# Centring of input chunks moved from GpSimd to VectorE, with a shorter chain of stages per chunk

## The chip, the cores and the metric

The kernel runs as one program on the eight cores of one Trainium2 chip. Nothing is exchanged between cores: each core computes 128 of the 1024 query positions of every batch, and all keys and values. The metric is device time in microseconds (us) of the slowest core. Five engines work side by side, each through its own list of instructions in order: TensorE (PE, matrix products), VectorE (DVE), ScalarE (ACT), GpSimd (POOL) and SyncE (SP, which here only issues transfers). They wait for each other by semaphores.

## The reference

One block of a network on x of shape (8 batches, 1024 tokens, 512 features):

```python
x = x + attention(layernorm(x))      # 16 heads of 32, causal, in- and out-projection
x = x + ffn(layernorm(x))            # recurrence over the 8 batches (128 -> gates f, i, g), then tanh
def layernorm(x): return (x - mean(x)) / sqrt(var(x) + 1e-5)
```

The change concerns the first `layernorm`, of batches 2 to 7 (the third batch and on): `x - mean` is the centring, the multiplication by `1/sqrt(var + eps)` the scaling.

## The kernel before, in words

Every matrix is held as two 16-bit parts, a high part and a remainder, and a product of two matrices is three products of parts (`three_pass`, L812).

Attention runs through 32 groups (8 batches of 4 groups of 4 heads), and a group through 8 units, u = 0 to 7, one per 128 keys. In a unit TensorE makes scores (L949, mask L951), a piece of the key or value projection for later groups (L812) and the product of probabilities and values of three units earlier (L967). ScalarE makes exponentials (L1141 high part, L1144 full precision), GpSimd the remainder of the probabilities (L1344).

Row maxima for the next group are found during units 2 to 5: six products on TensorE (two of L916, four of L922), each reduced on VectorE (L1530 for the first two, L1534 for the four others). Two banks alternate, so the third product waits until VectorE has reduced the first. In unit 6 VectorE splits the maxima (`max_parts`, L1545 to L1547). At the end of unit 7 TensorE turns them (`max_rows`, L932), ScalarE copies the result beside the queries (L1127, tile `qs`), and only then may TensorE make the first scores of the next group (L949, 128 columns). Between L932 and these scores TensorE has one piece of the key projection, six products of L812. I call this place the group boundary.

A batch's input comes transposed, in four chunks e = 0 to 3 of 128 features by 1024 tokens, into tile `xt`, of which there are two places. A chunk goes through stages: load (SyncE, L607), `center` (before: GpSimd, L1327; it subtracts the mean, which lies in `moments`), `scale` (VectorE, L1484), `chunk_high` (ScalarE, L1092: the 16-bit high part, tile `xn`), `remainder` (GpSimd, L1337). Two batches ahead of their use, the stages are spread over the 32 units of a batch by a table: chunk e starts at unit 12, 14, 20 or 28 (the third batch: 19, 21, 27, 29), and `CHUNK_STAGES` gives how many units later each stage stands. So unit 15, 23 and 31 are last units (u = 7) of a group, 16 and 24 first ones. In a unit these stages stand ahead of VectorE's maxima and of ScalarE's copy L1127.

The second batch (`shared`) has a table of its own, and its chunks are divided between both engines. The order of instructions on each engine follows from one list of steps, `TIMELINE`, so moving a step moves it in every engine's list and in SyncE's queue. VectorE also has pieces of the later weights (L1594, later L1623), the low parts of keys and values (L1503, L1508), and the previous batch's tail (L1576 to L1587, L1561).

Of the kernel before, what the change touches and what calls it, by code (L numbers as in the profile page):

```python
# [32 lines left out]
EC = E // P  # L33
# [49 lines left out]

STATS_AT, MOMENTS_OUT_AT, MOMENTS_IN_AT, CHUNKS_AT = (-9, -8, -1, 0), 2, 6, (12, 14, 20, 28)
LOAD_FIRST_AT, LOAD_AFTER = (2, 4), 6
CHUNK_STAGES = ((0, "center"), (3, "scale"), (4, "chunk_high"), (5, "remainder"))

THIRD_STATS_AT, THIRD_LATER, THIRD_CHUNKS_AT = (6, 7, 11, 12), 10, (19, 21, 27, 29)

# [21 lines left out]
def normalisation():  # L111
# [3 lines left out]
    def put(unit, *step):  # L115
        at.setdefault(unit, []).append(step)

    for b in range(2, B):
# [7 lines left out]
        for e, first in enumerate(chunks):  # L126

            put(start + (LOAD_FIRST_AT[e] if e < 2 else chunks[e - 2] + LOAD_AFTER), "load_chunk", b, e)
            for after, stage in CHUNK_STAGES:
                put(start + first + after, stage, b, e)  # L130
# [254 lines left out]
def build(nc, a):  # L385
    with ExitStack() as ctx:
        ctx.enter_context(nc.allow_non_contiguous_dma(reason="means and scales of 8 tokens a partition"))

        def sb(name, shape, dt):
            return ctx.enter_context(nc.sbuf_tensor(name, shape, dt))  # L390

        def sem(name):
            return ctx.enter_context(nc.semaphore(name))

        def slots(name, count=2):
            return [sem(f"{name}{s}") for s in range(count)]

        def scratch(name, shape, dt):
# [48 lines left out]
        top, all_top, floor, scale, inv = (sb(name, [P, 5], F32) for name in  # L447
                                           ("top", "all_top", "floor", "w_scale", "w_inv"))
# [61 lines left out]
        xs_first_loaded, xt_first_loaded = slots("xs_first_loaded", TT // 2), slots("xt_first_loaded", EC)  # L510
# [3 lines left out]
        xt_loaded, centered, scaled = slots("xt_loaded"), sem("centered"), sem("scaled")  # L514
# [34 lines left out]
        def chunk_at(b, e):  # L549
            return xt_second[:, e - 2] if b == 1 and e >= 2 else xt_v[:, e % 2]  # L550
# [5 lines left out]
        def shared(b):  # L556

            return b == 1
# [681 lines left out]
        def _(pool):  # L1240
# [76 lines left out]
                nc.gpsimd.tensor_tensor(token_moments[:, 1], var_eps[:, :], power[:, :], ALU.pow).then_inc(moments_done, 1)  # L1317

            def center(b, e):
                if shared(b):  # L1320
                    if e % 2 == 0:
                        return
                    pool.wait_ge(xt_first_loaded[e], 16)
                else:
                    pool.wait_ge(xt_loaded[e % 2], 16 * ((b - 2) * EC // 2 + e // 2 + 1))
                pool.wait_ge(moments_loaded, 16 * b)
                nc.gpsimd.tensor_tensor(chunk_at(b, e), chunk_at(b, e), moments_v[:, 0], ALU.subtract).then_inc(centered, 1)  # L1327

# [24 lines left out]
            def output(b):  # L1353

                if b % 2:
# [6 lines left out]
                 "fill_probabilities": fill_probabilities, "fill_ones": fill_ones, "weight_low": weight_low,  # L1362
                 "shift_rows": shift_rows,
                 "token_moments": token_moments_, "center": center, "remainder": remainder, "scores": scores,
                 "ln2_stats": ln2_stats, "output": output})

        @block.vector
        def _(dve):
            links = [0]  # L1370

            def after(instruction):

                instruction.then_inc(own, 1)
                links[0] += 1
                dve.wait_ge(own, links[0])
# [93 lines left out]
                                               ALU.mult, ALU.subtract).then_inc(w_done, 1)  # L1470

            def center(b, e):
                if not shared(b) or e % 2:
                    return
                dve.wait_ge(xt_first_loaded[e], 16)
                dve.wait_ge(moments_loaded, 16 * b)
                after(nc.vector.tensor_tensor(chunk_at(b, e), chunk_at(b, e), moments_v[:, 0], ALU.subtract))

            def scale_chunk(b, e):
                if not shared(b):  # L1480
                    dve.wait_ge(centered, EC // 2 + (b - 2) * EC + e + 1)
                elif e % 2:
                    dve.wait_ge(centered, e // 2 + 1)
                nc.vector.tensor_tensor(chunk_at(b, e), chunk_at(b, e), moments_v[:, 1], ALU.mult).then_inc(scaled, 1)  # L1484

# [176 lines left out]
            def output(b):  # L1662
# [7 lines left out]
                if b == B - 1:  # L1670
# [3 lines left out]
                 "first_copy": first_copy, "token_stats": token_stats, "token_moments": token_moments_,  # L1674
                 "weight_tops": weight_tops, "weight_turn": weight_turn, "weight_split": weight_split, "weight_low": weight_low,
                 "center": center,
                 "scale": scale_chunk, "remainder": remainder, "queries_low": queries_low, "keys_low": keys_low,
                 "values_low": values_low,
                 "max_chunk": max_chunk, "max_parts": max_parts, "heads_norm": heads_norm, "heads_low": heads_low,
# [58 lines left out]
```

## Time and profile before

| | us |
|---|---|
| two timed runs | 839.53 and 830.70, median 835.12 |
| profiled execution | 844.4, span of the slowest core (4) 842.6 |
| spans of the eight cores | 817.4 to 842.6 |
| TensorE busy in the span | 757.5 (90%) |
| VectorE, ScalarE, GpSimd busy | 537.5, 459.9, 385.9 |
| granted TensorE clock, core 4 and core 1 | 0.942 and 0.976 |

The profiled execution lies 9.3 us over the median of the timed runs; on core 4 the granted clock was 0.76 to 0.87 in the stretches from 100 to 260 us, on core 1 0.95 to 1.00 there. After that both cores mostly show 1.00. Busy shares are averages over a start (to about 95 us), attention (to about 690 us) and the recurrence; the chunks of the batches in question are handled between 130 and 560 us.

### The profile page before, as it was taken

The page shows a single profiled execution, that of the slowest core. Times are in us where ns is not written, and L with a number is a line of the kernel's source. Part 1 is how long each engine was busy: PE and PEld are TensorE (multiplying, and loading weights), DVE is VectorE, ACT ScalarE, POOL GpSimd, SP SyncE. Part 2 cuts the span into 40 slices and gives each one's busy share as a digit, 9 for nine tenths or more (in the row PEclk, how much of TensorE's full clock was granted, in tenths as well). Part 3 has the DMA queues.
Part 4 walks back from the last instruction along what each step waited for, and adds up shares of the span by engine and source line. Part 5 has one row for each costly group of instructions (what it writes and reads, how often), then busy time and mean ns, then how long its engine had stood idle before and what let it go on. Part 6 is the DMA issues. An engine that isn't in the chain of part 4 may idle for free.

```text
span 842.6 us, 21101 instructions; the slowest of 8 cores (817.4 to 842.6 us)
## 1 busy us (share of the span) xinstructions
PE 757.5 (90%) x8242; PEld 475.6 (56%) x8242; DVE 537.5 (64%) x1252; ACT 459.9 (55%) x940; POOL 385.9 (46%) x374
## 2 busy tenths in 40 slices
PE   1678799999999999999998998999999989999992
PEld 0343355445556554555554564555555579999991
DVE  5786965884777588687857767565654435434447
ACT  4333554664656576666767766566775563332223
POOL 5515824772865576477557656572333330000002
PEclk9989788888889999999999999899999999999997
DMA  8626156655475656738665564545575340300002
GB/s 262 213 56 214 48 152 177 187 145 169 120 182 154 198 147 161 239 101 240 174 197 156 167 186 131 168 119 166 170 226 157 114 140 14 127 2 2 3 2 100
DMA packets 74658, 119.71 MB, mean 142 GB/s; under 512 B 26176, under 2 KB 37440, under 8 KB 72512
## 3 DMA queue, kind: packets, MB, share of 16 engines
q1 hardware_dynamic: 68800, 110.50, 44.7%
q10 hardware_dynamic: 5760, 7.87, 3.7%
q8 instruction: 66, 1.08, 0.5%
q14 instruction: 32, 0.26, 0.1%
HBM read 75.28 MB, written 14.74 MB: 107 GB/s over the span
## 4 chain that ended last, share of the span: by engine, by line
PE 67%; DVE 11%; issue 6%; DMA 5%; POOL 4%; SPq 4%; ACT 3%; ACTq 1%; DVEq 0%; POOLq 0%
PE ps L812 51%; PE ps L967 5%; PE ps L949 4%; PE ps L922 3%; PE ps L916 2%; POOL xt L1327 2%; SPq L689 2%; DVE xt L1484 1%; DMA xt<-in_x_t 1%; DMA moments_dram<-token_moments 1%; PE ps L823 1%; DVE kstage L1503 1%; POOL pt L1344 1%; DVE piece_parts L1623 1%; DMA v<-in_w_att 1%
## 5 line engine op out<-in xcount | busy, mean ns | idle before, releaser
L1344 POOL TENSOR_TENSOR pt<-p,pt 128x512 f16<-128x512 f32 (+7 forms) x256 | 203.4, 802 | 255.7 <-ACT p L1144 255.2
L812 PE MATMUL ps<-xn,w_in 128*128 128x512 f16 (+1 forms) x1152 | 226.5, 346 | 2.0 <-DVE xn L1424 1.8
L812 PE MATMUL ps<-w_in,xn 128*128 128x512 f16 x768 | 196.7, 397 | 0.1
L1141 ACT ACTIVATE pt<-ps,exp_scale 128x512 f16<-128x512 f32 (+7 forms) x256 | 128.1, 501 | 87.0 <-PE ps L951 81.9
L812 PEld LDWEIGHTS ps<-xn,w_in 128*128 128x128 f16 x1152 | 92.9, 102 | 81.8 <-issue 32.1
L1534 DVE CUSTOM_DVE_ANT_0 unmaxed<-ps,mask_q,mx_from 128x512 bf16<-128x512 f32 x128 | 93.8, 748 | 60.0 <-PE ps L922 57.9
L1144 ACT ACTIVATE p<-ps,exp_scale 128x512 f32<-128x512 f32 (+7 forms) x256 | 129.0, 504 | 2.4 <-POOL pt L1344 2.3
L967 PEld LDWEIGHTS ps<-v,pt 128*128 128x128 f16 x2048 | 95.1, 99 | 51.2 <-issue 18.6
L812 PEld LDWEIGHTS ps<-w_in,xn 128*128 128x128 f16 x768 | 75.1, 101 | 82.0 <-issue 26.1
L967 PE MATMUL ps<-v,pt 128*128 128x65 f16 x2048 | 107.3, 196 | 1.3 <-ACT o_raw L1163 1.1
L949 PE MATMUL ps<-qs,ks 128*128 128x128 f16 (+7 forms) x1024 | 80.0, 199 | 6.8 <-ACT qs L1127 5.3
L1121 ACT ACTIVATE v<-ps 128x512 f16<-128x512 f32 x64 | 39.2, 613 | 85.2 <-PE ps L812 38.2
L1212 ACT ACTIVATE xs<-ps,gate_bias,gate_scale 128x128 f32<-128x128 f32 x96 | 36.9, 453 | 79.7 <-PE ps L812 79.7
L1503 DVE TENSOR_TENSOR kstage<-ps,kstage 128x512 f16<-128x512 f32 x64 | 43.8, 685 | 49.5 <-ACT kstage L1108 49.5
L812 PE MATMUL ps<-v,xn 128*128 128x128 f16 x1152 | 68.4, 219 | 0.0
L812 PE MATMUL ps<-kstage,w_in 128*128 128x128 f16 x1152 | 68.2, 219 | 0.0
L1530 DVE CUSTOM_DVE_ANT_0 unmaxed<-ps,mask_q 128x512 bf16<-128x512 f32 x64 | 43.3, 686 | 37.5 <-PE ps L916 37.4
L949 PEld LDWEIGHTS ps<-qs,ks 128*128 128x128 f16 x1024 | 53.7, 99 | 22.0 <-ACT qs L1127 16.4
L812 PEld LDWEIGHTS ps<-kstage,w_in 128*128 128x128 f16 x1152 | 65.4, 98 | 0.5
L812 PEld LDWEIGHTS ps<-v,xn 128*128 128x128 f16 x1152 | 65.3, 98 | 0.0
L922 PE MATMUL ps<-ks,qs 96*128 96x512 f16 x128 | 50.5, 399 | 16.2 <-DVE mx_late L1530 13.8
L1327 POOL TENSOR_TENSOR xt<-xt,moments 128x1024 f32<-128x1024 f32 x25 | 59.8, 2393 | 9.1 <-DMA xt<-in_x_t 6.4
(141 smaller groups left out, 944.0 us busy)
## 6 DMA issues: line engine op xcount, KB each, us to landing
ks<-kstage SPq DMA_DIRECT2D x264, 64.0 KB, 2.3
piece<-in_w_ff SPq DMA_DIRECT2D x64, 256.0 KB, 5.0
xt<-in_x_t SPq DMA_DIRECT2D x26, 512.0 KB, 5.1
xs<-in_x_nat SPq DMA_DIRECT2D x24, 512.0 KB, 5.7
ff_dram<-piece_parts SPq DMA_DIRECT2D x32, 256.0 KB, 4.2
ks<-kstage ACTq DMA_DIRECT2D x120, 64.0 KB, 2.3
moments<-moments_dram SPq DMA_DIRECT2D x7, 1024.0 KB, 8.0
pt<-in_x_nat SPq DMA_DIRECT2D x8, 512.0 KB, 8.6
```

Source lines behind the costliest of these rows:

```text
L812: last = nc.tensor.matmul(out, lhs(x, e), rhs(y, e), start=start and e == 0 and k == 0, stop=stop and e == EC - 1 and k == len(PASSES) - 1 ...
L922: nc.tensor.matmul(ps[:, MAXB + count % 2, :], qs[0:3 * D, b % 2, g, h, :], ks_v[0:3 * D, n % K_SLOTS, h, 0:HALF], start=True, stop=True). ...
L949: nc.tensor.matmul(bank[:, h, 0:NQ - u * OWN], ks_v[:, n % K_SLOTS, h, u * P:(u + 1) * P], qs[:, b % 2, g, h, u * OWN:NQ], start=h == 0, s ...
L967: last = nc.tensor.matmul(bank[:, h], pt_v[:, u, l, h, :], v_v[:, b % 2, u, g * HG + h, :], start=(u, h, l) == (0, 0, 0), stop=(u, h, l) = ...
L1121: nc.scalar.activation(v_v[:, b % 2, t, :, 0:D], work(use).rearrange("p (h d) -> p h d", h=H), ACT.Copy).then_inc(v_high, 1)
L1141: nc.scalar.activation(pt_v[:, u, 0, :, u * OWN:NQ], bank, ACT.Exp, scale=exp_scale[:, 0:1])
L1144: nc.scalar.activation(p32[:, count % 2, :, 0:columns], bank, ACT.Exp, scale=exp_scale[:, 0:1]).then_inc(exp_done, 1)
L1327: nc.gpsimd.tensor_tensor(chunk_at(b, e), chunk_at(b, e), moments_v[:, 0], ALU.subtract).then_inc(centered, 1)
L1344: nc.gpsimd.tensor_tensor(pt_v[:, u, 1, :, u * OWN:NQ], p32[:, count % 2, :, 0:NQ - u * OWN], pt_v[:, u, 0, :, u * OWN:NQ], ALU.subtract). ...
L1503: nc.vector.tensor_tensor(kstage_v[:, 1, cols], work(USE["keys", n, half]), kstage_v[:, 0, cols], ALU.subtract).then_inc(k_done, 1)
L1530: nc.vector.tensor_tensor_reduce(unmaxed[:, count % 2], ps[:, MAXB + count % 2, :], mask_q[:, HALF:T], -1.0 / SHIFT_ROW, -MASKED, ALU.add, ...
L1534: nc.vector.tensor_tensor_reduce(unmaxed[:, count % 2], ps[:, MAXB + count % 2, :], mask_q[:, 0:HALF], -1.0 / SHIFT_ROW, mx_from[:, h:h + ...
```

## The change

`center` of all chunks from the third batch on goes from GpSimd's list to VectorE's, with an added wait for the load and for the means on VectorE, and a wait of VectorE for its own result (`after`). VectorE no longer waits for GpSimd ahead of `scale`. The table of stages becomes: center one unit later than before, scale one unit earlier, high part one earlier, remainder one earlier.

```diff
-CHUNK_STAGES = ((0, "center"), (3, "scale"), (4, "chunk_high"), (5, "remainder"))
+CHUNK_STAGES = ((1, "center"), (2, "scale"), (3, "chunk_high"), (4, "remainder"))
 # gpsimd
             def center(b, e):
-                if shared(b):
-                    if e % 2 == 0:
-                        return
-                    pool.wait_ge(xt_first_loaded[e], 16)
-                else:
-                    pool.wait_ge(xt_loaded[e % 2], 16 * ((b - 2) * EC // 2 + e // 2 + 1))
+                if not shared(b) or e % 2 == 0:
+                    return
+                pool.wait_ge(xt_first_loaded[e], 16)
 # vector
             def center(b, e):
-                if not shared(b) or e % 2:
-                    return
-                dve.wait_ge(xt_first_loaded[e], 16)
+                if shared(b):
+                    if e % 2:
+                        return
+                    dve.wait_ge(xt_first_loaded[e], 16)
+                else:
+                    dve.wait_ge(xt_loaded[e % 2], 16 * ((b - 2) * EC // 2 + e // 2 + 1))
                 dve.wait_ge(moments_loaded, 16 * b)
                 after(nc.vector.tensor_tensor(chunk_at(b, e), chunk_at(b, e), moments_v[:, 0], ALU.subtract))
             def scale_chunk(b, e):
-                if not shared(b):
-                    dve.wait_ge(centered, EC // 2 + (b - 2) * EC + e + 1)
-                elif e % 2:
+                if shared(b) and e % 2:
                     dve.wait_ge(centered, e // 2 + 1)
```

ScalarE's list around the group boundary after unit 15 of batch 6. Before (L1127 copies the turned maxima to `qs`, L1092 makes a chunk's high part):

```order
L1203 ACTIVATE piece_parts<-piece,ff_scale 128x512
L1141 ACTIVATE pt<-ps,exp_scale 128x4x16
L1144 ACTIVATE p<-ps,exp_scale 128x4x16
L1127 ACTIVATE qs<-ps 32x512
L1141 ACTIVATE pt<-ps,exp_scale 128x512
L1144 ACTIVATE p<-ps,exp_scale 128x512
L1092 ACTIVATE xn<-xt 128x1024
```

The same place of the changed kernel:

```order
L1203 ACTIVATE piece_parts<-piece,ff_scale 128x512
L1141 ACTIVATE pt<-ps,exp_scale 128x4x16
L1144 ACTIVATE p<-ps,exp_scale 128x4x16
L1092 ACTIVATE xn<-xt 128x1024
L1127 ACTIVATE qs<-ps 32x512
L1141 ACTIVATE pt<-ps,exp_scale 128x512
L1144 ACTIVATE p<-ps,exp_scale 128x512
```

The high part now stands ahead of the copy to `qs`, where it stood behind the next group's first exponentials. The same holds after units 23 and 31 of batches 3 to 7; in the third batch it is the other way round (it stood at u = 7 and now stands at u = 6).

VectorE's list in units 13 to 15 of batch 6, before (L1484 is the scaling, L1545 to L1547 the split of the maxima):

```order
L1534 ISA unmaxed,mxall<-ps,mask_q,mx_from 128x512
L1534 ISA mxall 128x1
L1508 TENSOR_TENSOR v<-ps,v 128x16x32
L1576 SCALAR_TENSOR_TENSOR x<-ps,y_scale,x_own 128x512
L1545 TENSOR_REDUCE ps<-mxall 128x4
L1546 TENSOR_REDUCE mparts<-mxall 128x4
L1547 TENSOR_TENSOR mparts<-ps,mparts 128x4
L1581 BN_STATS stats<-x 128x6
L1582 BN_AGGR mean_var<-stats 128x2
L1484 TENSOR_TENSOR xt<-xt,moments 128x1024
L1508 TENSOR_TENSOR v<-ps,v 128x16x32
L1587 TENSOR_SCALAR normed<-x,mean_var,rstd 128x512
```

And changed (line numbers are two or three lower; L1477 is the centring, L1482 the scaling, L1532 a maximum):

```order
L1477 TENSOR_TENSOR xt<-xt,moments 128x1024
L1532 ISA unmaxed,mxall<-ps,mask_q,mx_from 128x512
L1532 ISA mxall 128x1
L1506 TENSOR_TENSOR v<-ps,v 128x16x32
L1574 SCALAR_TENSOR_TENSOR x<-ps,y_scale,x_own 128x512
L1543 TENSOR_REDUCE ps<-mxall 128x4
L1544 TENSOR_REDUCE mparts<-mxall 128x4
L1545 TENSOR_TENSOR mparts<-ps,mparts 128x4
L1482 TENSOR_TENSOR xt<-xt,moments 128x1024
L1579 BN_STATS stats<-x 128x6
L1580 BN_AGGR mean_var<-stats 128x2
L1477 TENSOR_TENSOR xt<-xt,moments 128x1024
```

A centring now stands ahead of the last maximum of unit 13, the scaling right behind the split of the maxima, and the next chunk's centring ahead of the tail's normalisation. TensorE's and SyncE's lists are unchanged.

## Rows read from the trace of the kernel before

**Rows 1.** The page: span, then busy time and share of two engines.
```profile
span 842.6 us, 21101 instructions; the slowest of 8 cores (817.4 to 842.6 us)
PE 757.5 (90%) x8242; PEld 475.6 (56%) x8242; DVE 537.5 (64%) x1252; ACT 459.9 (55%) x940; POOL 385.9 (46%) x374
```
**Rows 2.** Waits of TensorE, 95 to 640 us: who for whom, total us, times, longest.
```profile
PE ps L922 <- DVE mx_late L1530: 13.8, 6, 3.8
PE ps L949 <- ACT qs L1127: 4.6, 5, 2.2
```
**Rows 3.** The same waits of another core, core 1.
```profile
PE ps L922 <- DVE mx_late L1530: 14.7, 6, 5.4
PE ps L812 <- POOL xn L1337: 0.5, 1, 0.5
```
**Rows 4.** Stretches of 20 us: busy time of each engine, then clock, DMA share, GB/s.
```profile
440.00:460.00 20.00, 17.56 (x174) 9.51 (x172) 14.63 (x27) 14.42 (x30) 15.02 (x12) 1.00 0.48 135
460.00:480.00 20.00, 18.28 (x168) 9.86 (x169) 16.65 (x34) 13.31 (x28) 13.68 (x14) 0.91 0.63 180
520.00:540.00 20.00, 16.22 (x143) 8.82 (x141) 14.91 (x28) 11.56 (x24) 14.15 (x12) 0.83 0.58 168
```
**Rows 5.** The line of the scaling: ns shortest/median/longest, first and last start.
```profile
L1484 DVE TENSOR_TENSOR xt<-xt,moments x26: 1208/1554/3244, 82.8 to 554.1; 128x1024 f32<-128x1024 f32 x26
```
**Rows 6.** Groups of instructions by shape: busy us, mean ns, idle before.
```profile
L1327 POOL TENSOR_TENSOR xt<-xt,moments 128x1024 f32<-128x1024 f32 x25 | 59.8, 2393 | 9.1 <-DMA xt<-in_x_t 6.4 <-DMA moments<-moments_dram 2.7
L1337 POOL TENSOR_TENSOR xn<-xt,xn 128x1024 f16<-128x1024 f32 x25 | 55.9, 2237 | 0.0
L1092 ACT ACTIVATE xn<-xt 128x1024 f16<-128x1024 f32 x26 | 27.6, 1062 | 7.5 <-DVE xt L1484 7.5
```
**Rows 7.** Timeline of a boundary in the third batch: start, duration, [idle before].
```profile
151.62 0.24 PE L932 MATMUL ps<-ident,mparts 128*32 128x128 f16 x1
152.58 1.06 ACT L1092 ACTIVATE xn<-xt 128x1024 f16<-128x1024 f32 x1 [0.52 <-DVE xt L1484]
153.66 0.59 ACT L1127 ACTIVATE qs<-ps 32x512 f16<-32x512 f32 x1
154.31 0.43 PE L949 MATMUL ps<-qs,ks 128*128 128x128 f16 x4 [0.76 <-ACT qs L1127]
```
**Rows 8.** Timeline of a boundary without a high part, batch 7.
```profile
540.10 0.32 ACT L1144 ACTIVATE p<-ps,exp_scale 128x64 f32<-128x64 f32 x1
540.44 0.59 ACT L1127 ACTIVATE qs<-ps 32x512 f16<-32x512 f32 x1
541.08 0.40 PE L949 MATMUL ps<-qs,ks 128*128 128x128 f16 x4
```
**Rows 9.** Timeline, batch 6, units 12 to 19.
```profile
435.29 0.75 DVE L1534 CUSTOM_DVE_ANT_0 unmaxed<-ps,mask_q,mx_from 128x512 bf16<-128x512 f32 x1 [0.76 <-PE ps L922]
438.64 2.36 POOL L1327 TENSOR_TENSOR xt<-xt,moments 128x1024 f32<-128x1024 f32 x1
439.46 2.62 DVE L1484 TENSOR_TENSOR xt<-xt,moments 128x1024 f32<-128x1024 f32 x1
441.14 0.40 PE L949 MATMUL ps<-qs,ks 128*128 128x128 f16 x4
448.61 0.68 DVE L1530 CUSTOM_DVE_ANT_0 unmaxed<-ps,mask_q 128x512 bf16<-128x512 f32 x1
449.35 0.39 PE L922 MATMUL ps<-ks,qs 96*128 96x512 f16 x1 [1.68 <-DVE mx_late L1530]
```
**Rows 10.** Timeline, batch 6, the boundary after unit 23.
```profile
452.66 0.62 SPq L607 DMA_DIRECT2D xt<-in_x_t  x1
457.71 2.35 POOL L1327 TENSOR_TENSOR xt<-xt,moments 128x1024 f32<-128x1024 f32 x1 [2.71 <-DMA xt<-in_x_t]
461.58 0.40 PE L949 MATMUL ps<-qs,ks 128*128 128x128 f16 x4 [2.21 <-ACT qs L1127]
```
**Rows 11.** TensorE's timeline, batch 7, unit 19.
```profile
528.13 0.61 PE L922 MATMUL ps<-ks,qs 96*128 96x512 f16 x1 [3.78 <-DVE mx_late L1530]
```

## The prediction

> **What bounds the kernel now.** I read the busy times first: TensorE is busy for 90% of the span, VectorE for 64% [rows 1]. During attention TensorE is nearly always at work, so the change can only remove waits of TensorE or add some, and the next view is the list of those waits [rows 2]. Two matter in the units where chunks are handled. One is L922, the third product of a group's row maxima, which waits for VectorE's first maximum: 13.8 us in 6 waits, of which 3.8 us fall at 99 us, ahead of these chunks, so 10.0 us in 5 waits concern us. The other is L949, a group's first scores, waiting for ScalarE's copy to `qs`: 4.6 us in 5. Core 1, whose clock was hardly reduced, shows as much of the first, 14.7 us [rows 3]. The end of a chunk's chain, the remainder, is waited for just once, for 0.5 us on core 1 [rows 3]: a shorter chain as such buys next to nothing. What counts is where the stages stand in the lists of VectorE and ScalarE.
>
> **What the change costs and brings, part by part.** Batches 2 to 7 have four chunks each, so 24 centrings move.
>
> *GpSimd* loses 24 x 2.39 = 57 us [rows 6]. TensorE hardly waits for GpSimd itself. What comes back is one wait: in batch 6 the third chunk's load landed late, GpSimd stood 2.71 us in its centring with the remainders of probabilities behind it, ScalarE came late to its copy, and TensorE waited 2.21 us [rows 10]. Gain at least 0, at most these 2.2 us; I take them all.
>
> *VectorE* gains 24 operations of the same form as the scaling. Alone one takes 1.21 us; the longest scaling took 3.24 us [rows 5]. The difference is GpSimd: in batch 6 a scaling that ran beside a centring took 2.62 us [rows 9], 1.41 more than alone. The centring had 1.54 us left when the scaling began (438.64 + 2.36 - 439.46), so VectorE stood still for about as long. The Trainium skill ("SBUF — State Buffer", section "SBUF: two separate sides") states that an operation of VectorE with two inputs in SBUF and one of GpSimd exclude each other for the whole instruction; these rows agree. By that rule alone the time in which either holds the other out falls by 24 x (2.35 - 1.21) = 27 us, and one would expect a faster kernel. The rows say that the place matters more.
>
> *The window before the first maximum* (chunks 0 and 1, units 13 to 18). In batch 6 VectorE finishes the fourth of the six maxima at 436.04 us and starts the next group's first one at 448.61 [rows 9]: 12.6 us in which the timeline shows hardly a gap, and TensorE then waits 1.68 us for it. The change puts two centrings into this window, 2 x 1.21 = 2.42 us. The collision of 1.41 us between scaling and centring goes. So the least shift is 2.42 - 1.41 = +1.0 us. Only gaps that the centrings could fill would make it less. The most: the first remainder (2.24 us [rows 6]) is a unit earlier and now meets VectorE inside the window, where before it fell mostly behind it: 1.0 + 2.2 = +3.2 us. I take +2.0, nearer to neither end, since three of the five windows hold two more VectorE operations of the kind that GpSimd holds up (L1623). Five windows (batches 3 to 7): 5 x 2.0 = +10 us; bounds 4 x 1.0 - 2.1 = 1.9 us (batch 7 waits 3.78 us [rows 11], by other collisions, and may come down to batch 6's 1.68) and 5 x 3.2 = 16 us.
>
> *The group boundary.* `chunk_high` of chunks 0, 2 and 3 now stands at u = 7 just ahead of ScalarE's copy to `qs`. The trace has this order in the third batch, and there TensorE waits: the high part takes 1.06 us, the copy follows at once, and the first scores come 0.76 us late [rows 7]. At a boundary without it the copy ends at 541.03 and the scores start at 541.08 [rows 8]: ScalarE has no slack, since it came straight from its exponentials. So a high part there costs between 0.76 us (some slack, as in the third batch) and its whole 1.06 us. The boundary after unit 15 lies inside the window above and is counted there. Those after units 23 and 31 are 2 x 5 = 10: four in batches 3 and 4, where ScalarE has no L1203 ahead of it, at 0.76, and six at 1.06: 3.0 + 6.4 = +9.4 us; bounds 10 x 0.4 = 4 (as if half were hidden) and 10.6. From this goes the wait behind GpSimd, 2.2. In the third batch, which has two such boundaries, the high parts leave u = 7 for u = 6, and waits of 2 x 0.76 us go; since ScalarE still does them ahead of the copy, I take two thirds, -1.0, between 0 and -1.5. At chunk 2 VectorE may itself stand waiting for the load; the load stands behind pieces that VectorE finishes in the window above, so TensorE and VectorE shift against it and I take 0 here (the price is with the rivals).
>
> *The clock.* The stretch from 520 to 540 us, in which TensorE waited 3.78 us, shows a granted clock of 0.83 [rows 4, 11]; 460 to 480 us shows 0.91, with the wait of 2.21 us in it [rows 4, 10]; 440 to 460 us shows 1.00, with the wait of 1.68 us [rows 4, 9]. 
>
> *Sum:* 10 + 9.4 - 2.2 - 1.0 + 2 = +18.2 us. Against its own 844.4 us the profiled execution would become 862.6. That execution lies 9.3 us over the median of the two timed runs, with a clock reduced from 100 to 260 us that has nothing to do with the change; so I put the sum on the median: 835.1 + 18.2 = 853.3.
>
> **The rivals.**
>
> *Faster: GpSimd was the brake.* VectorE no longer stands beside a 2.35 us centring, the ln2 steps on GpSimd come up to 2.4 us earlier, and the window before the first maximum gets shorter than 12.6 us. If all waits of the chunk units went, 10.0 + 4.6 us [rows 2] and the lost clock of 3.4 + 1.8 us [rows 4] come back: 835 - 20 = 815. Half of it: 825. For it speaks the 2.62 us scaling; against it that VectorE's own added work in a window exceeds the collision that goes. It decides if the window shrinks by more than the 1 us that each boundary loses. The Trainium skill ("Perfetto Trace Analysis", section "Optimizing GPSIMD Operations") advises other engines where possible, GpSimd being slower in general; by that rule this rival wins.
>
> *No difference.* The later start of the first scores gives VectorE time, so the wait at L922 shrinks by what the boundary loses, and ScalarE's high part at u = 7 finds slack in batches 3 and 4. Then only the six dear boundaries (6.4) less the wait that goes (2.2) remain: 835 + 4 = 839. For it: the waits at L922 are there to shrink, 10.0 us.
>
> *Much slower: VectorE stands still for a load.* The third chunk's load landed 2.71 us after GpSimd came to it [rows 10]. On VectorE the centring of chunk 2 stands ahead of the last maximum and of the split that the boundary needs, so in batches 4 to 7 TensorE would wait for load, centring, maximum, split, scaling and high part in a row, some 2.7 us more each: 853.3 + 11 = 864.
>
> **From these the numbers.** Chances: the sum above 0.50, no difference 0.25, faster 0.12, much slower 0.13. The time is that of the likeliest, 853. Its own range, from the bounds: 1.9 + 4 - 2.2 - 1.5 - 1.8 = +0.4 at the least and 16 + 10.6 + 5 = +32 at the most (no wait gone, no gain in the third batch); few terms stand at their ends together, so +8 to +27, 843 to 862. With the other cases, 833 to 867 leaves out the larger part of the faster rival and the ends of the slow ones. 2% is 16.7 us, about what a measurement of this kernel can tell from no change: over 851.8 or under 818.4. Of the sum's case 0.28 lies above and 0.22 within, the much slower one above (0.13), the no-difference case within (0.25), half of the faster rival within (0.06). So slower 0.41, within 0.53, faster 0.06.
>
> **What would show each step.** In the changed profile: L949 waits for `qs` at most boundaries after units 15, 23 and 31, 0.7 to 1.5 us each, with L1092 just ahead of the copy on ScalarE, and none of it in the third batch. L922 waits for VectorE's first maximum 2 to 4 us in batches 4 to 6, and the stretch from fourth maximum to first one exceeds 12.6 us. GpSimd is busy for some 57 us less, VectorE for 13 to 29 us more. If VectorE's total grows by less than 10 us, collisions weighed more than I think and the faster rival gains. If the centring of chunk 2 shows idle time ahead of it for the load on VectorE, the much slower rival is at work. The prediction is wrong if TensorE's waits in the units of the chunks sum to less than the 14.6 us of now.

## The result and the profile after

The changed kernel took 861.28 us (median of 11 runs, 851.77 to 864.33), the kernel before 842.21 (10 runs, 830.70 to 848.02): a ratio of 1.027, 95% interval 1.019 to 1.035. It is slower, as the interval lies clear of 1; whether by more than 2% the interval leaves open. Where the cores of one die ran at a lower granted clock (down to 0.81), a run took up to 926 us; the ratios leave such runs out and the medians do not, so 861.28 by 842.21 is 1.023 and not 1.027, and the median of e4 below, 861.9, would be 853.3 without them. The prediction said 853, with 833 to 867 as its range. Its chances put a difference within 2% (0.53) ahead of slower (0.41), though its number lies 2.2% over its base.

The page of the changed kernel, span and busy times, to be read against [rows 1]:

```profile
span 858.2 us, 21106 instructions; the slowest of 8 cores (842.9 to 858.2 us)
PE 756.6 (88%) x8242; PEld 474.2 (55%) x8242; DVE 572.1 (67%) x1276; ACT 463.9 (54%) x940; POOL 335.9 (39%) x350
```

GpSimd is busy for 50 us less (57 were forecast), VectorE for 34.6 us more, and TensorE's busy time is what it was: what is new is waiting. The profiled execution took 860.2 us.

Which core is slowest depends on the granted clock, so I compare cores of like clock. Core 1 is a good pair: clock 0.976 in the profile before and 0.975 after, span 817.4 and then 842.9, +25.5 us. Its waits of TensorE, 95 to 660 us (who for whom, total us, times, longest), first three more of the kernel before, to be read with [rows 3], then those of the changed kernel:

```profile
PE ps L949 <- ACT qs L1127: 3.8, 5, 1.2
PE ps L922 <- DVE mxall L1534: 3.1, 5, 1.7
PE ps L932 <- DVE mparts L1547: 0.4, 1, 0.4
```

```profile
PE ps L949 <- ACT qs L1127: 16.5, 15, 1.1
PE ps L922 <- DVE mx_late L1528: 14.2, 9, 3.9
PE ps L922 <- DVE mxall L1532: 9.3, 6, 4.6
PE ps L932 <- DVE mparts L1545: 5.3, 11, 0.9
```

L949, the wait for the copy to `qs`, went from 3.8 us in 5 waits to 16.5 in 15: one at each boundary after units 15, 23 and 31 of batches 3 to 7, and none in the third batch. The wait for the first maximum (`mx_late`) is as large as it was.

One such boundary, on core 7, batch 6, after unit 15 (start, duration, [idle before it and who ended that]):

```profile
446.66 1.22 DVE L1477 TENSOR_TENSOR xt<-xt,moments 128x1024 f32<-128x1024 f32 x1
450.10 0.16 DVE L1545 TENSOR_TENSOR mparts<-ps,mparts 128x4 f16<-128x4 f32 x1
450.18 1.22 DVE L1482 TENSOR_TENSOR xt<-xt,moments 128x1024 f32<-128x1024 f32 x1
450.41 0.22 PE L932 MATMUL ps<-ident,mparts 128*32 128x128 f16 x1 [0.28 <-DVE mparts L1545]
451.43 1.06 ACT L1092 ACTIVATE xn<-xt 128x1024 f16<-128x1024 f32 x1 [0.27 <-DVE xt L1482]
452.51 0.59 ACT L1127 ACTIVATE qs<-ps 32x512 f16<-32x512 f32 x1
453.16 0.40 PE L949 MATMUL ps<-qs,ks 128*128 128x128 f16 x4 [1.13 <-ACT qs L1127]
456.24 3.11 POOL L1334 TENSOR_TENSOR xn<-xt,xn 128x1024 f16<-128x1024 f32 x1
457.88 2.02 DVE L1559 TENSOR_TENSOR parts<-normed,parts 128x512 f16<-128x512 f32 x1
461.25 0.68 DVE L1528 CUSTOM_DVE_ANT_0 unmaxed<-ps,mask_q 128x512 bf16<-128x512 f32 x1
462.00 0.61 PE L922 MATMUL ps<-ks,qs 96*128 96x512 f16 x1 [2.30 <-DVE mx_late L1528]
```

It reads from top to bottom as one chain. The centring (446.66) stands ahead of the last maximum, so the split (450.10) is 0.28 us late for L932. The scaling comes behind the split, the high part (451.43) behind the scaling, and the copy (452.51) behind the high part: TensorE stands 1.13 us. Below, the remainder on GpSimd (456.24) takes 3.11 us, where its mean before was 2.24 [rows 6], and `parts` on VectorE beside it takes 2.02, where it took 0.67 before (core 4, batch 6). From the end of the fifth of the six maxima (446.74) to the first one of the next group (461.25) it is 14.5 us, where it was 12.6 between the same two [rows 9]; the prediction calls that fifth maximum the fourth.

### The profile page after: what moved, and what is told of

Its sections match the earlier page's. It is cut to its first block, busy times and chain, and to the rows that moved or that the text cites. A ratio compares the mean times of both kernels' runs of the same rounds, so it can differ in the third digit from the quotient of the medians.

```text
span 858.2 us, 21106 instructions; the slowest of 8 cores (842.9 to 858.2 us)
## 1 busy us (share of the span) xinstructions
PE 756.6 (88%) x8242; PEld 474.2 (55%) x8242; DVE 572.1 (67%) x1276; ACT 463.9 (54%) x940; POOL 335.9 (39%) x350
## 4 chain that ended last, share of the span: by engine, by line
PE 56%; DVE 19%; DMA 9%; issue 7%; ACT 3%; SPq 3%; POOL 1%; ACTq 0%; DVEq 0%; POOLq 0%
PE ps L812 44%; PE ps L967 4%; DMA xt<-in_x_t 3%; PE ps L949 3%; DVE xt L1482 3%; PE ps L922 2%; DVE xt L1477 2%; DMA moments_dram<-token_moments 2%; DMA moments<-moments_dram 2%; PE ps L916 1%; DVE stats L1389 1%; SPq L680 1%; DVE kstage L1501 1%; DVE parts L1559 1%; DVE v L1506 1%
## 5 line engine op out<-in xcount | busy, mean ns | idle before, releaser
L812 PE MATMUL ps<-xn,w_in 128*128 128x512 f16 (+1 forms) x1152 | 222.2, 341 | 2.0 <-DVE xn L1421 1.8
L812 PE MATMUL ps<-w_in,xn 128*128 128x512 f16 x768 | 199.1, 401 | 0.0
L812 PEld LDWEIGHTS ps<-xn,w_in 128*128 128x128 f16 x1152 | 92.0, 102 | 80.1 <-issue 28.5
L1532 DVE CUSTOM_DVE_ANT_0 unmaxed<-ps,mask_q,mx_from 128x512 bf16<-128x512 f32 x128 | 94.6, 749 | 55.7 <-PE ps L922 53.5
L812 PEld LDWEIGHTS ps<-w_in,xn 128*128 128x128 f16 x768 | 75.7, 101 | 83.4 <-issue 34.5
L949 PE MATMUL ps<-qs,ks 128*128 128x128 f16 (+7 forms) x1024 | 79.2, 197 | 17.8 <-ACT qs L1127 16.9
L949 PEld LDWEIGHTS ps<-qs,ks 128*128 128x128 f16 x1024 | 52.8, 98 | 33.9 <-ACT qs L1127 29.5
L812 PE MATMUL ps<-v,xn 128*128 128x128 f16 x1152 | 68.4, 219 | 0.0
L812 PE MATMUL ps<-kstage,w_in 128*128 128x128 f16 x1152 | 68.2, 219 | 0.0
L922 PE MATMUL ps<-ks,qs 96*128 96x512 f16 x128 | 50.3, 398 | 18.4 <-DVE mx_late L1528 14.9
L812 PEld LDWEIGHTS ps<-kstage,w_in 128*128 128x128 f16 x1152 | 65.4, 98 | 0.5
L812 PEld LDWEIGHTS ps<-v,xn 128*128 128x128 f16 x1152 | 65.3, 98 | 0.0
L1334 POOL TENSOR_TENSOR xn<-xt,xn 128x1024 f16<-128x1024 f32 x25 | 61.0, 2442 | 0.0
```

The lines of the kernel that those rows point to most:

```text
L812: last = nc.tensor.matmul(out, lhs(x, e), rhs(y, e), start=start and e == 0 and k == 0, stop=stop and e == EC - 1 and k == len(PASSES) - 1 ...
L922: nc.tensor.matmul(ps[:, MAXB + count % 2, :], qs[0:3 * D, b % 2, g, h, :], ks_v[0:3 * D, n % K_SLOTS, h, 0:HALF], start=True, stop=True). ...
L949: nc.tensor.matmul(bank[:, h, 0:NQ - u * OWN], ks_v[:, n % K_SLOTS, h, u * P:(u + 1) * P], qs[:, b % 2, g, h, u * OWN:NQ], start=h == 0, s ...
L1334: nc.gpsimd.tensor_tensor(xn_v[:, b % 2, 1, e], chunk_at(b, e), xn_v[:, b % 2, 0, e], ALU.subtract).then_inc(xn_done, 1)
L1532: nc.vector.tensor_tensor_reduce(unmaxed[:, count % 2], ps[:, MAXB + count % 2, :], mask_q[:, 0:HALF], -1.0 / SHIFT_ROW, mx_from[:, h:h + ...
```

## The experiments

**Theories.** *Place*: the cost sits where the table puts the stages (high part ahead of the copy, centring ahead of the last maximum, two chunks in the window before the first maximum). *Load*: 24 more operations on VectorE cost it wherever they stand. *Standing still*: VectorE waits for the chunks' loads, and all that stands behind in its list waits too.

The time of a run is that of its slowest core, and most cores ran at a mean granted clock of either 0.96 and more or about 0.94, changing from run to run; so the table has, beside the median, the median span of all cores of either band (number of cores in brackets; cores outside both bands are left out, in e7 20 of 48). The time of the kernel before in the same series was 844.0 us for e1 to e4, 829.8 for e5 to e8 and for e12, 830.4 for e9 to e11. By the upper band it was 822.0 to 823.0 in all four, so the bands can be compared across series. For e1 to e4 no ratio is on record.

| kernel | us | ratio to before (95%) | band of 0.96 and more | band of 0.925 to 0.95 |
|---|---|---|---|---|
| before | | 1 | 822.8 (392) | 838.5 (44) |
| changed | 861.3 | 1.027 (1.019 to 1.035) | 845.9 (64) | 856.4 (40) |
| e1 VectorE, old table | 869.9 | | 848.7 (19) | 863.2 (22) |
| e2 GpSimd, new table | 858.4 | | 840.4 (23) | 848.9 (20) |
| e3 high part behind the copy | 850.5 | | 833.7 (22) | 844.9 (22) |
| e4 and centring behind the split | 861.9 | | 837.8 (20) | 848.1 (24) |
| e5 e3, third batch on GpSimd | 838.2 | 1.009 (1.006 to 1.013) | 831.2 (40) | |
| e6 changed, loads sooner | 847.1 | 1.022 (1.019 to 1.025) | 841.2 (40) | |
| e7 e3, chunks at 8 and 10 | 857.9 | 1.034 (1.031 to 1.038) | 847.6 (26) | |
| e8 before, chunks at 8 and 10 | 848.3 | 1.023 (1.020 to 1.026) | 838.9 (43) | |
| e9 e3, chunks at 10 and 18 | 833.1 | 1.003 (1.000 to 1.006) | 823.5 (96) | |
| e10 before, chunks at 10 and 18 | 820.6 | 0.987 (0.984 to 0.989) | 815.0 (44) | |
| e11 e9, third batch on GpSimd | 825.3 | 0.994 (0.992 to 0.997) | 817.8 (96) | |
| e12 e10, scaling sooner | 819.6 | 0.988 (0.985 to 0.990) | 813.3 (48) | |

### The two halves of the change, each alone

**e1**, the changed kernel with the old table:

```diff
-CHUNK_STAGES = ((1, "center"), (2, "scale"), (3, "chunk_high"), (4, "remainder"))
+CHUNK_STAGES = ((0, "center"), (3, "scale"), (4, "chunk_high"), (5, "remainder"))
```

> VectorE centres as in the changed kernel, but every stage keeps the unit it had before (0, 3, 4, 5). Place theory (the cost sits where the table puts the stages): the waits of TensorE at L949 fall from 16 us to under 6, since the high part is behind the copy to qs again; the split of the maxima has nothing of a chunk ahead of it at u = 7, so the L932 wait of 5 to 8 us goes back under 2; the third batch's loads are waited for on VectorE longer than now (centring a unit earlier). Time 846 to 853, ratio to before 1.005 to 1.013. Load theory (24 more operations on VectorE cost it wherever they stand): as the changed kernel, 858 to 864, ratio 1.02 to 1.03. Standing-still theory (VectorE waiting for chunk loads is the price): the loads are needed a unit, about 5 us, earlier, so L1477 waits 15 us and more for xt and the time is 860 to 870.

Measured: 869.9 us, the slowest of all. On core 1 L949 waits 0.9 us in 2, as the place theory said of it, but L922 waits 26.3 us for `mxall`. The line of the centring (idle before it: us, times), and one case:

```profile
  DMA xt<-in_x_t: 24.0, 6
467.49 1.23 DVE L1477 TENSOR_TENSOR xt<-xt,moments 128x1024 f32<-128x1024 f32 x1 [5.75 <-DMA xt<-in_x_t]
469.57 0.61 PE L922 MATMUL ps<-ks,qs 96*128 96x512 f16 x1 [5.59 <-DVE mxall L1532]
```

VectorE stands 5.75 us for a load, and TensorE 5.59 us for the maximum behind it. So the standing-still theory holds for this kernel: centring on VectorE cannot stay in the unit that it had on GpSimd. Centring a unit later was the part of the table that the move needed.

**e2**, the kernel before with late stages as in the change:

```diff
-CHUNK_STAGES = ((0, "center"), (3, "scale"), (4, "chunk_high"), (5, "remainder"))
+CHUNK_STAGES = ((0, "center"), (2, "scale"), (3, "chunk_high"), (4, "remainder"))
```

> GpSimd centres as before (at unit 0 of a chunk), but scaling, high part and remainder are one unit earlier as in the changed kernel (2, 3, 4): the table alone. Place theory: the high part stands ahead of the copy to qs, so L949 waits 1.1 us at each of 15 boundaries, 14 to 17 us against 3 to 5; less the waits that fit behind it, 850 to 858, ratio 1.01 to 1.02. Load theory: VectorE has no operation more than before, so 840 to 845, ratio 1.00.

Measured: 858.4 us, 18 and 10 us over the kernel before by band, with not one operation more on VectorE: the load theory's 840 to 845 falls. On core 1 L949 waits 26.1 us in 15, more than I expected. At a third chunk (batch 6, core 1) the chain has a stage more:

```profile
454.84 2.36 POOL L1327 TENSOR_TENSOR xt<-xt,moments 128x1024 f32<-128x1024 f32 x1 [2.52 <-DMA xt<-in_x_t]
457.23 1.55 DVE L1484 TENSOR_TENSOR xt<-xt,moments 128x1024 f32<-128x1024 f32 x1 [2.87 <-POOL xt L1327]
458.82 1.06 ACT L1092 ACTIVATE xn<-xt 128x1024 f16<-128x1024 f32 x1 [0.77 <-DVE xt L1484]
459.90 0.59 ACT L1127 ACTIVATE qs<-ps 32x512 f16<-32x512 f32 x1
460.54 0.61 PE L949 MATMUL ps<-qs,ks 128*128 128x128 f16 x4 [2.94 <-ACT qs L1127]
```

A late load now reaches TensorE through GpSimd, VectorE and ScalarE. With the old table the units between the stages took it up.

Together with e1 this splits the loss, by the upper band: the new table alone costs 17.6 us, VectorE's centring alone 25.9, and both together 23.1. With the new table the engine adds 5.5 us; the two costs do not add up.

### Undoing the places

**e3**, the changed kernel with the late stages of batches 3 to 7 a unit later (excerpt):

```diff
-            for after, stage in CHUNK_STAGES:
+            for after, stage in (CHUNK_STAGES if b == 2 else LATER_STAGES):
+LATER_STAGES = ((1, "center"), (2, "scale"), (4, "chunk_high"), (5, "remainder"))
```

> The changed kernel with one thing undone in batches 3 to 7: the high part and the remainder stand one unit later (4, 5), as before, while centring and scaling stay on VectorE at 1 and 2; the third batch is as in the changed kernel. Place theory: the 15 waits of 1.1 us at L949 go, L949 falls from 16 us to under 4; L932 (5 to 8 us) and the third batch's waits (6 us) stay. 845 to 851, 12 to 15 us under the changed kernel. Load theory: the waits move to L922 instead, 857 to 863.

Measured: 850.5 us, 12.2 and 11.5 us under the changed kernel by band. On core 4 L949 waits 0.2 us in all; in the changed kernel it was 16.5 on this core too:

```profile
PE ps L922 <- DVE mx_late L1528: 17.7, 7, 3.7
PE ps L922 <- DVE mxall L1532: 7.1, 6, 2.8
PE ps L932 <- DVE mparts L1545: 3.7, 8, 0.9
PE ps L949 <- ACT qs L1127: 0.2, 1, 0.2
```

The wait at the window's end in batch 6, same core:

```profile
442.56 0.61 PE L922 MATMUL ps<-ks,qs 96*128 96x512 f16 x1 [3.66 <-DVE mx_late L1528]
```

Half the loss is the place of the high part (and of the remainder, which moved with it). Part of it came back elsewhere: the first maximum is now waited for 3.66 us in each of batches 5 to 7, where the changed kernel had 2.30 and, just ahead, 1.13 at the boundary.

**e4**, e3 with centring and scaling a unit later too (excerpt):

```diff
+LATER_STAGES = ((2, "center"), (3, "scale"), (4, "chunk_high"), (5, "remainder"))
```

> As the run before, and centring and scaling of batches 3 to 7 also stand one unit later (2, 3, 4, 5): centring at u = 6 behind the split of the maxima, for chunks 0, 2 and 3. Place theory: L949 under 4 us and L932 under 2 us besides; left are the window before the first maximum (L922 about 2.3 us a batch) and the third batch's loads: 841 to 848. Load theory: 857 to 863. Standing-still theory: the load has a unit more, so L1477 waits for xt in the third batch alone.

Measured: 861.9 us, by band 3 to 4 us over e3 instead of under it. Of the waits at L949 nothing is left and of those at L932 1.3 us, as expected, but on core 4 the first maximum is waited for 24.9 us, 7 more than in e3. Moving both stages carried the second chunk's scaling into the last unit before the first maximum. I had looked at the wait that goes, not at what the stage is moved ahead of.

**e5**, e3 with the third batch back on GpSimd (excerpt; VectorE's side changes to match, and `LATER_STAGES` is that of e3):

```diff
 # gpsimd, center
-                if not shared(b) or e % 2 == 0:
+                if b > 2 or shared(b) and e % 2 == 0:
-CHUNK_STAGES = ((1, "center"), (2, "scale"), (3, "chunk_high"), (4, "remainder"))
+CHUNK_STAGES = ((0, "center"), (3, "scale"), (4, "chunk_high"), (5, "remainder"))
```

> As e3 (high part and remainder of batches 3 to 7 a unit later, VectorE centring), and the third batch back on GpSimd with its old table. Place theory: VectorE no longer stands for the third batch's loads and means, so the waits at L922 between 120 and 170 us (1.5 to 6 us a core in e3) go and two waits of 0.8 us at L949 come; cores with a granted clock of 0.96 and more should come from e3's 834 to about 829, those at 0.925 to 0.95 from 845 to about 841. Standing-still rival as the main price: to within 2 us of the kernel before, 822 and 838. Load theory (any centring on VectorE costs): no change against e3, 834 and 845.

Measured: 838.2 us, 2.5 us under e3 in the upper band, half of what I expected. On core 1 the waits at L922 between 130 and 170 us are gone, and two at L949 came, 2.15 us at 148 us and 0.48 us at 165 us, where I had expected 0.8 each.

**e6**, the changed kernel, loads one unit sooner:

```diff
-LOAD_FIRST_AT, LOAD_AFTER = (2, 4), 6
+LOAD_FIRST_AT, LOAD_AFTER = (2, 4), 5
```

> The changed kernel with the loads of chunks 2 and 3 one unit earlier (5 units behind the chunk whose place they take, in place of 6), which the earlier remainder allows. Standing-still theory: VectorE's waits for xt at L1477 (5 to 7 us) go, L932 waits over 1 us go, time 853 to 857 (by clock level 840 and 851 against 846 and 856). Place theory: VectorE's waits shrink as well, but L949 keeps 15 waits and 16 us and the window before the first maximum its 2.3 us in batches 5 to 7; 857 to 861, by clock level 843 to 846 and 854 to 856.

Measured: 847.1 us, 4.7 us under the changed kernel in the upper band. On core 1 VectorE's centring waits 0.7 us for `xt` where it waited 6.8, and among TensorE's waits are:

```profile
PE ps L949 <- ACT qs L1127: 16.3, 15, 1.1
PE ps L922 <- DVE mxall L1532: 5.2, 6, 1.7
PE ps L932 <- DVE mparts L1545: 3.2, 8, 0.9
```

So VectorE's standing still for loads costs the changed kernel about 5 of its 23 us; L949 is untouched. The 847.1 lies under both expectations because the kernel before took 829.8 in this series; by band, 841.2 lies nearer to the standing-still theory (840) than to the other (843 to 846).

### The window before the first maximum

**e7** and **e8**: chunks 0 and 1 of batches 3 to 7 out of the window, in e3 and in the kernel before (here and below the line is cut at its start):

```diff
-2, 6, (12, 14, 20, 28)
+2, 6, (8, 10, 20, 28)
```

> As e3, and in batches 3 to 7 chunks 0 and 1 start at units 8 and 10 in place of 12 and 14: their centring and scaling leave the window before the first maximum in which VectorE also has the previous batch's last step. Place theory: the 3.66 us waits at L922 in batches 5 to 7 fall under 1 us, L922 for the first maximum from 15 to 19 us to 4 to 8 us, the clock with it; by clock level 824 and 834 against e3's 834 and 845, that is 832 to 840 for the whole chip, at or below the kernel before. Load theory: VectorE has the same operations, so the wait only moves to the window of units 9 to 10, 845 to 852.

> The kernel before (GpSimd centring, its own table) with the same move: chunks 0 and 1 of batches 3 to 7 start at units 8 and 10. Place theory: the window loses two scalings and a collision, so the 1.7 to 3.8 us waits at L922 go: 828 to 836 against 842, by clock level 814 and 830 against 822 and 838. If the window's wait has nothing to do with the chunks (the tail alone is late): 840 to 845. Against e7 it tells what centring on VectorE is worth once it stands in a good place: equal within 3 us by the place theory, e7 10 us worse by the load theory.

Measured: 857.9 and 848.3 us, worse than their models by 14 and 16 us in the upper band. Every range that I had given failed, for a reason that I had not looked at: the means had not landed. The centring of e7 on core 1 (idle before it, then one case), and that of e8 on GpSimd, core 1 too:

```profile
  DMA moments<-moments_dram: 38.3, 7
431.73 1.45 DVE L1477 TENSOR_TENSOR xt<-xt,moments 128x1024 f32<-128x1024 f32 x1 [5.52 <-DMA moments<-moments_dram]
342.49 2.36 POOL L1327 TENSOR_TENSOR xt<-xt,moments 128x1024 f32<-128x1024 f32 x1 [2.92 <-DMA moments<-moments_dram]
344.89 2.04 DVE L1484 TENSOR_TENSOR xt<-xt,moments 128x1024 f32<-128x1024 f32 x1 [1.52 <-POOL xt L1327]
```

That tells nothing of the window itself, so I tried later units, by which the means should have landed.

**e9** and **e10**: the same with units 10 and 18; **e11**: e9 with the third batch as in e5.

```diff
-2, 6, (12, 14, 20, 28)
+2, 6, (10, 18, 20, 28)
```

> As e3, and chunks 0 and 1 of batches 3 to 7 start at units 10 and 18 in place of 12 and 14: centring at 11 and 19, scaling at 12 and 20, so the window before the first maximum (units 13 to 18) holds none of the four operations, and the centring at 11 comes two units later than the one of e7 that stood 5.5 us for the means. Place theory: the 3.66 us waits at L922 in batches 5 to 7 fall under 1 us, L1477 waits for nothing in batches 3 to 7; by clock level 822 to 826 and 836 to 839 against e3's 834 and 845, ratio to before 1.00. Load theory: the four operations cost it wherever they stand, 834 and 845 again, ratio 1.01 to 1.015.

> The kernel before with the same starts, units 10 and 18 (GpSimd centring at 10 and 18, VectorE scaling at 13 and 21). Place theory: the window before the first maximum loses a scaling and its collision, so the waits of 1.7 to 3.8 us at L922 in batches 5 to 7 go; GpSimd may still meet the means late at unit 10 (up to 1 us, in none of TensorE's waits): 2 to 8 us under the kernel before, ratio 0.990 to 0.998. If the centring on GpSimd is the better place as such, it stays 5 us and more below e9.

> As e9, with the third batch centred by GpSimd with its old table (as e5). Place theory: e5 took 2.5 us off e3 on cores of a granted clock of 0.96 and more, so 2 to 3 us under e9, ratio to before 0.995 to 1.000. Load theory: as e5, ratio 1.009.

Measured: e9 takes 10.2 us off e3 in the upper band, e10 7.8 us off the kernel before, and e11 5.7 off e9. On core 1 of e9 the only wait for the first maximum that is left is the one at 99 us, ahead of these chunks:

```profile
PE ps L922 <- DVE mxall L1532: 11.9, 12, 4.9
PE ps L812 <- DVE kstage L1501: 8.0, 7, 2.1
PE ps L922 <- DVE mx_late L1528: 4.2, 1, 4.2
```

So the window is the second large place, and it was a cost of the kernel before as well. The load theory, 834 for e9, falls: the same operations, elsewhere, cost 10 us less. VectorE still waits 4.7 us for a load in e9's third batch; in batches 3 to 7, where I had expected no wait, core 1 has none for a load and one of 0.82 us for the means. e10 falls below its expected ratio (0.990 to 0.998) and e11 below its own (0.995 to 1.000): the third batch, 2.5 us in e5, is worth 5.7 here. And e10 stays 8.5 us under e9 in the upper band, more than the 5 that I had set as the sign of GpSimd being the better place; e11 shows that 5.7 of them are the third batch.

What centring on VectorE is worth in a good place: e11 and e10 differ in the engine of batches 3 to 7 and the table of stages, and e11 is 4.7 us slower (2.8 in the upper band). So a part of the loss is left with the window empty. In e11 the window is as empty, but on core 1 TensorE waits 8.3 us for `kstage` (3.6 in e10), which stands behind a centring on VectorE. The largest case:

```profile
409.40 1.22 DVE L1477 TENSOR_TENSOR xt<-xt,moments 128x1024 f32<-128x1024 f32 x1 [1.00 <-DMA moments<-moments_dram]
411.69 0.69 DVE L1501 TENSOR_TENSOR kstage<-ps,kstage 128x512 f16<-128x512 f32 x1
412.43 2.76 PE L812 MATMUL ps<-w_o,turned 128*128 128x512 f16 x12 [2.28 <-DVE kstage L1501]
```

I have not separated the engine from the table there. The Trainium skill ("Perfetto Trace Analysis", section "Optimizing GPSIMD Operations") advises to use other engines than GpSimd where possible; in this pair the kernel that does so is the slower one.

**e12**, e10 with the scaling a unit sooner and the third batch's chunks, but for the last, a unit later:

```diff
-CHUNK_STAGES = ((0, "center"), (3, "scale"), (4, "chunk_high"), (5, "remainder"))
+CHUNK_STAGES = ((0, "center"), (2, "scale"), (4, "chunk_high"), (5, "remainder"))
-(19, 21, 27, 29)
+(20, 22, 28, 29)
```

> As e10 (GpSimd centring, starts at units 10 and 18), with two more moves. The scaling stands two units behind the centring in place of three: in e10 the scaling of chunk 1 at unit 21 ran beside the centring of chunk 2, took 3.15 us and stood ahead of the last maximum, which TensorE waited 1.43 us for at L932, five times. And the third batch starts at units 20, 22, 28, 29 in place of 19, 21, 27, 29, so that its high parts leave the unit of the copy to qs, where TensorE waited 2.26 us at 148 us. Place theory: the five waits of 1.43 and the one of 2.26 us go, 5 to 9 us under e10, 811 to 816, ratio to before 0.977 to 0.983. If the collision only moves with the scaling: 817 to 822, ratio 0.984 to 0.990.

Measured: 819.6 us, 1 us under e10 (1.7 in the upper band) where the place theory said 5 to 9; it is the second case that I had set, 817 to 822. The five waits of 1.43 us at L932 are gone. Others came, as on core 1, where the third batch's load was late:

```profile
165.37 2.34 POOL L1327 TENSOR_TENSOR xt<-xt,moments 128x1024 f32<-128x1024 f32 x1 [3.69 <-DMA xt<-in_x_t]
167.75 1.43 DVE L1484 TENSOR_TENSOR xt<-xt,moments 128x1024 f32<-128x1024 f32 x1 [4.98 <-POOL xt L1327]
```

TensorE then waits 1.80 us at 175 us for the first maximum. e10 and e12 beat both kernels, by 1.2 to 1.3% against the kernel before: less than 2%, with intervals clear of 1.

## Why the prediction was right or wrong

Term by term, on core 1, from the waits of its two traces:

| step | forecast, us | core 1, us |
|---|---|---|
| window before the first maximum, five | +10 | +8.2 |
| boundaries after units 23 and 31, ten | +9.4 | +10.9 |
| wait behind GpSimd | -2.2 | -2.1 |
| third batch | -1.0 | +5.4 |
| L932 at those ten boundaries | no term | +2.5 |
| clock | +2 | -1.8 |
| sum | +18.2 | +23.1 of +25.5 |

- **The window** was right in kind. In it are five waits of 1.13 us at L949, 2.8 us at L932 and 9.5 us at the first maximum, where 0.4 at L932 and 9.4 at the first maximum stood before. Batches 5 and 6 show the +2.0 each (0.28 + 1.13 + 2.30 against 1.67), batches 3 and 4 +2.2. Batch 7 gained a little: 0.38 and 3.79 became 0.48, 1.13 and 2.31. The 2 to 4 us that the prediction looked for at the first maximum in batches 4 to 6 are there in 5 and 6 alone; batch 4 has 1.30. e9 shows that the chunks are what makes the window late. The faster rival needed the window to shrink; it grew to 14.5 us (core 7, batch 6).
- **The boundaries** were right in what stands ahead of what, and e3 shows it by taking the waits away. But the price was not the high part less ScalarE's slack, as I had it: I took 0.76 us in batches 3 and 4 for want of L1203, and three of the four waits there are 1.13, more than the whole 1.06 of a high part; the ten together pass the upper bound of 10.6. What I had left out is the scaling: it stands right behind the split, and at most of these boundaries ScalarE itself stands for it, so its slack counts for nothing. Batch 3, after unit 23, core 1:

```profile
226.43 1.06 ACT L1092 ACTIVATE xn<-xt 128x1024 f16<-128x1024 f32 x1 [0.80 <-DVE xt L1482]
```

  Where ScalarE does not stand (after unit 31 of batches 5 to 7), the wait is 1.09.
- **The third batch** is the step that failed. I saw the two waits at `qs` leave (0.60 and 0.48 us on core 1, gone) and gave no price to VectorE's two new waits. The centring of that batch, then TensorE behind it, core 1:

```profile
138.00 1.23 DVE L1477 TENSOR_TENSOR xt<-xt,moments 128x1024 f32<-128x1024 f32 x1 [1.72 <-DMA moments<-moments_dram]
158.39 1.56 DVE L1477 TENSOR_TENSOR xt<-xt,moments 128x1024 f32<-128x1024 f32 x1 [4.13 <-DMA xt<-in_x_t]
140.08 0.39 PE L922 MATMUL ps<-ks,qs 96*128 96x512 f16 x1 [1.84 <-DVE mxall L1532]
160.80 0.61 PE L922 MATMUL ps<-ks,qs 96*128 96x512 f16 x1 [4.62 <-DVE mxall L1532]
```

  Means and loads are what I had set to 0 on VectorE. On core 7, where the clock was reduced just there, only 1.05 us is left of it. The same undoing gives 2.5 us in e5 and 5.7 in e11, so the price of the whole step depends on the rest of the kernel.
- **The rival of the standing load** is partly true beside the forecast. In the later batches it strikes now and then: 4.06 us at L932 on core 0 in batch 7, behind a centring that stood 4.60 us, and 1.30 and 2.37 us on core 7. I had made it a case of its own at +11; e6 prices it at about 5, the third batch included.
- **The clock** went the other way. The stretches of core 4 that answer to [rows 4] (us, busy time of each engine, then the clock):

```profile
440.00:460.00 20.00, 16.30 (x152) 8.58 (x150) 17.18 (x30) 13.16 (x24) 12.91 (x11) 0.91 0.46 130
520.00:540.00 20.00, 16.28 (x164) 9.03 (x165) 16.17 (x26) 14.21 (x29) 13.60 (x13) 1.00 0.49 139
```

  520 to 540 us has as much busy TensorE as before, 16.3 us of 20, and shows 1.00, not 0.83; the stretch with the last third of batch 6's window shows 0.91, where it was 1.00. On core 1 the loss from 95 to 640 us (each stretch of 5 us times what its clock lacks to 1) fell from 8.6 to 6.8 us, although 160 to 180 us, with the third batch's wait of 4.62 us ahead of it, now shows 0.85 where it was 1.00. I had counted the waits of a window as one.
- **VectorE's work** grew by 34.6 us, above the 13 to 29 forecast. The collisions with GpSimd did not end with the centring: GpSimd's remainder went from a mean of 2.24 us to 2.44 and met pieces and `parts` on VectorE (the 2.02 us above). The Trainium skill's rule of exclusion between the two engines ("SBUF — State Buffer", section "SBUF: two separate sides"; it holds for VectorE with two inputs in SBUF against a GpSimd operation that reads SBUF) fits these two rows.
- **The base** is why 853 and not 861. The sum was 18.2; the medians differ by 19.1. I set it on the median of two runs, 835.1, since the profile showed a clock reduced from 100 to 260 us. More runs put the kernel before at 842.2, and the profiled time plus the sum, 862.6, came nearer. No step of the prediction could tell which base the runs would show: in the series of e5 to e12 the kernel before took 829.8 to 830.4, with nearly every core at 0.96 and more.

So on this core the steps were 6.4, 2.5 and 1.5 us too low (third batch, L932, boundaries) and 3.8 and 1.8 too high (clock, window), and the sum 4.9 too low. By the medians, where the slowest core counts, it was off by 0.9; that is luck, as errors of up to 6.4 us cancel in it. What stays open: how the last 2.4 us of core 1 are made up, and how e11's 4.7 us over e10 divide between engine and table.

## What to carry to other kernels

Before a step moves to another engine's list, look at what stands behind it there. A wait for a load that an idle engine takes in costs the full wait on the engine that feeds the critical one, and an operation of 1 us ahead of a short copy costs 1 us each time. A long chain with units to spare between its stages is a cover for late loads; shortening a chain that nobody waits for gives that cover away. And when a wait stands in a window that holds two steps, move one of them before moving work between engines: that gave 1.3% here, and the engine change gave nothing.

## What was not expected of the hardware

A wait in two pieces can leave the clock alone where the same wait in one does not. Batch 7's 3.79 us at L922 (core 1, before) came with a granted clock of 0.96 from 480 to 560 us; as 1.13 and 2.31 us, some 9 us apart, they came with 1.00. On core 4 the wait of 3.78 us [rows 11] stood at 0.83 [rows 4]. The three single waits of 3.66 us in e3 (core 4) lie in or just ahead of stretches of 0.91, 0.83 and 0.85. It isn't a rule: in batch 6 of core 4 and in batch 5 of core 1 the two pieces show 0.91. A single wait of 4.62 us (core 1, after, 160.80) was followed by six products of L812 in 2.77 us, where six took 1.46 us at 168.81.
